# The first row strips of a two-pass graph kernel: loads released one panel later, and the first flip put behind the last panel's

## Chip, cores and metric

One core of a Trainium2 chip. The metric is the device time of one launch in microseconds, lower is better. Everything is float32.

## What is computed

Two graph layers share one 5120 x 5120 matrix `adj`. Cut to what matters:

```python
h = relu(layernorm(x))                       # x is 5120 x 64
e = h scaled and multiplied by 64 x 64 weights, plus h
t = adj.T @ e                                # 5120 x 64
hh = adj @ t                                 # 5120 x 64
x1 = x + layernorm(hh) * gamma + beta + h
f = relu(layernorm(x1))
deg = adj.sum(axis=1) + 1
out = x1 + concat(f, (adj @ f) / deg) @ W.T
```

`adj` has 105 MB. `adj.T @ e` and `adj @ t` are done on one reading of it, `adj @ f` needs a second one, since `f` depends on all of the first.

## The kernel before

**First pass: 20 column panels.** Panel `i` is columns 256 i to 256 i + 255 of `adj`, all 5120 rows, loaded as five chunks of 1 MB (`L325`, from the SyncE queue alone) into five of the twenty places of the ring `big`. For a panel TensorE first runs `share` (80 matmuls at L435) to get this panel's part of `adj.T @ e`. VectorE flips each chunk in 32 x 32 blocks in place (`flip`, L807, five of 128x2048 a panel) as soon as `share` is through with it, and copies the sum out of PSUM (`panel_sum`, L827). TensorE turns it (`turn_t`, L447), ScalarE copies it into `t_sb` (16 copies at L667), and `add_panel` (L458 and L465) adds the panel's part of `adj @ t` from the flipped chunks. In step `i` TensorE runs `share(i)`, `add_panel(i-1)`, `turn_t(i)`; in the last step `turn_t(19)` comes ahead of `add_panel(18)`, and `add_panel(19)` follows the loop. `add_panel` of a panel adds to the semaphores `panel_used` and `rest_odd`: that is when the panel's places come free.

**Middle.** When all panels are used, VectorE and ScalarE copy the sums from PSUM (L862, L691), and the two layer norms follow until `f_sb` is there (L896, L898).

**Second pass: 50 strip pieces.** A piece is 2 MB of `adj` by rows. It lies in two neighbouring places of the same ring, so nine pieces (`SLOTS`) fit. Each is loaded by four DMAs of 512 KB, one for each 32 partitions: the SyncE queue has partitions 0 to 63 (L334), the ScalarE queue partitions 64 to 127 (L656, in `act_strips`); pieces 7 and 8 go by SyncE alone. Four of five pieces have rows of 2 KB, each fifth (4, 9, ...) has rows of 1 KB and so twice as many. VectorE flips a piece in place (`turn_piece`, L836, 128x4096), TensorE multiplies it with `f_sb` (L593, 16 matmuls a piece and 8 in each fifth), and the place is then loaded again with a later piece.

**What releases the first pieces.** `panels_before(n)` says how many panels must be used before the load of piece `n` may be issued. Before the change it is 17 for pieces 0 and 1, 18 for 2, 3 and 4, 19 for 5 and 6, 20 for 7 and 8. SyncE waits for that number ahead of the piece's DMAs, in one queue of instructions. ScalarE issues the pieces of number `i` at the end of step `i` of its own loop, behind this step's 16 copies and ahead of the next step's:

```python
for n in range(SLOTS):
    if n not in SP_ALONE and panels_before(n) == i:
        act_strips(n)
```

VectorE flips pieces 0 to 3 (`FIRST` = 4) before it copies the sums of the first pass, and the others after `f_sb` is written.

Of the kernel before, what the change touches and what calls it, by code (L numbers as in the profile page):

```python
# [16 lines left out]
def gnn_kernel(nc, x, adj, w_u, diag_u, par_u, w_i, diag_i, par_i, gamma, beta, w_l1, out):  # L17
# [5 lines left out]
    CHUNKS = TILES // CT  # L23
# [8 lines left out]
    PANELS = N // CW  # L32
# [18 lines left out]
    with ExitStack() as ctx:  # L51
# [57 lines left out]
        def piece(n):  # L109
            at = n % SLOTS * SLOT  # L110
            return big[:, at:at + SLOT].rearrange("p (b c) -> p b c", b=8 if n % HALVES < 4 else 16)
# [122 lines left out]
        def both(ap, n):  # L234
            return ap.unsqueeze(2).to_broadcast([P, n, E])
# [4 lines left out]
        def tiles(k):  # L240
            return slice(CT * k, CT * k + CT)
# [25 lines left out]
        def loaded(n):  # L267

            return sum(4 * 16 * (2 if m % HALVES == 4 and m // HALVES >= 8 else 1)
                       for m in range(n % SLOTS, n + 1, SLOTS))  # L270

        def panels_before(n):

            return PANELS - 3 + (2 * n + 1) // CHUNKS

        SP_ALONE = (7, 8)
        FIRST = 4
# [34 lines left out]
        @block.sync  # L312
        def _(sp):
            for k in range(CHUNKS):
                sp.dma_start(xs[:, tiles(k), :], x_v[:, tiles(k), :]).then_inc(x_full[k], 16)
            for s in range(ALL):
                i, R = s // CHUNKS, s % CHUNKS
                if s == 3 * CHUNKS:
                    sp.wait_ge(e_ready, CHUNKS)
                    sp.wait_ge(res_ready, CHUNKS)  # L320
                    sp.wait_ge(late_t, 1)
                if s >= RING and R == 0:
                    sp.wait_ge(panel_used, 4 * (i - 3))
                    sp.wait_ge(rest_odd, 2 * CB * (i - 3))
                sp.dma_start(natural(s), a_chunk[R][:, :, i * CW:(i + 1) * CW]).then_inc(full[s % RING], 16)  # L325
            for n in range(UNITS):
                if n < SLOTS:
                    sp.wait_ge(panel_used, 4 * panels_before(n))
                    sp.wait_ge(rest_odd, 2 * CB * panels_before(n))
                else:  # L330
                    sp.wait_ge(unit_used, n - SLOTS + 1)
                for g in range(4 if n in SP_ALONE else 2):
                    for dst, src in strips(g, n):
                        sp.dma_start(dst, src).then_inc(unit_full[n % SLOTS], 16)  # L334
            sp.wait_ge(obuf_ready, GROUPS)
            for n in range(0, 3):
                dst, src = last_rows(n)
                sp.dma_start(dst, src).then_inc(stored_last, 16)
            sp.wait_ge(stored[0], 64 * 4 + 128)
            sp.wait_ge(stored[1], 64 * 4 + 32)  # L340
            sp.wait_ge(stored_last, 16 * 6)
# [262 lines left out]
        def _(act):  # L604
# [43 lines left out]
            def act_strips(n):  # L648
                if n < SLOTS:
                    act.wait_ge(panel_used, 4 * panels_before(n))  # L650
                    act.wait_ge(rest_odd, 2 * CB * panels_before(n))
                else:
                    act.wait_ge(unit_used, n - SLOTS + 1)
                for g in range(2, 4):
                    for dst, src in strips(g, n):
                        act.dma_start(dst, src).then_inc(unit_full[n % SLOTS], 16)  # L656
# [83 lines left out]
        def _(dve):  # L740
            chain = [0]

            def link(ins):
                chain[0] += 1
                ins.then_inc(dve_chain, 1)
                dve.wait_ge(dve_chain, chain[0])
# [56 lines left out]
            def flip(i, R):  # L803
                s = i * CHUNKS + R
                dve.wait_ge(shared, s + 1)
                blocks = natural(s).rearrange("p q (b c) -> p q b c", c=BLK)
                dve.transpose(blocks, blocks).then_inc(flipped, 1)  # L807
# [15 lines left out]
            def panel_sum(i):  # L823
                dve.wait_ge(shared, (i + 1) * CHUNKS)
                if i:
                    dve.wait_ge(t_psum, i)
                dve.tensor_copy(tT[:, :], TT[:, 0:CW]).then_inc(tT_ready, 1)  # L827

            def turn_piece(n):
                dve.wait_ge(unit_full[n % SLOTS], loaded(n))  # L830
                parts = 2 if n == UNITS - 1 else 1
                w = (512 if n % HALVES < 4 else 256) // parts
                for c in range(parts):

                    blocks = piece(n)[:, :, c * w:(c + 1) * w].rearrange("p b (c k) -> p b c k", k=BLK)
                    dve.transpose(blocks, blocks).then_inc(unit_t_full, 1)  # L836

            for i in range(PANELS):
                for R in range(CHUNKS):
                    flip(i, R)  # L840
                    if R == (2 if i else 0):
                        panel_sum(i)
                if i == PANELS - 2:
                    turn_piece(0)
                if i == 12:
                    dve.wait_ge(res_full, 16 * 32)
                    for k in range(CHUNKS):
                        dve.tensor_reduce(res_mean[:, tiles(k)], res[:, tiles(k), :], AX, ALU.add).then_inc(dve_chain, 1)
                    chain[0] += CHUNKS
                    dve.wait_ge(dve_chain, chain[0])  # L850
                    link(dve.tensor_scalar(res_mean[:, :], res_mean[:, :], 1.0 / E, None, ALU.mult))
                    for k in range(CHUNKS):
                        dve.tensor_tensor(res[:, tiles(k), :], res[:, tiles(k), :], both(res_mean[:, tiles(k)], CT),
                                          ALU.subtract).then_inc(res_mid, 1)

            for n in range(1, FIRST):
                turn_piece(n)
            dve.wait_ge(panel_used, 4 * PANELS)
            dve.wait_ge(rest_odd, 2 * CB * PANELS)
# [100 lines left out]
```

## Time and profile before

| | us |
|---|---|
| median of 3 runs | 681.23 |
| lowest, highest | 679.58, 681.98 |
| the profiled execution's own time | 681.76 |
| its span on the core | 680.0 |
| TensorE busy | 604.5 (89%) |
| VectorE busy | 510.7 (75%) |
| ScalarE busy | 111.5 (16%) |
| DMA mean over the span | 316 GB/s |

Read the shares by stage, not over the whole: the first pass ends near 390 us, the middle near 413 us, and the second pass takes the rest. In the views below a name ending in q (SPq, ACTq) is a sequencer issuing DMAs. "share" under DMA is the mean busy share of the core's 16 DMA engines, which can read slightly over 1.

### The profile page before, as it was taken

What the parts mean: (1) busy time and instruction counts of PE and PEld (TensorE: products, weight loads), DVE (VectorE), ACT (ScalarE), POOL (GpSimd) and SP (SyncE); (2) the same over time, 40 slices, a digit from 0 to 9 for tenths busy, and PEclk for the clock granted to TensorE, in tenths of its full rate; (3) what the DMA queues carried; (4) which work ended last, traced back from release to release, by engine and by line L of the source; (5) the groups of instructions that cost most, each with busy time, mean ns of one, the idle gap of its engine ahead of it and who ended that gap; (6) DMA issues with size and microseconds to landing.
All of it is one profiled execution on the core that took longest, in us unless ns stands there. A gap on an engine that the chain in (4) does not pass through costs nothing. (4 is left out here: it accounts for less than half of the span.)

```text
span 680.0 us, 16169 instructions
## 1 busy us (share of the span) xinstructions
PE 604.5 (89%) x7390; PEld 381.0 (56%) x7390; DVE 510.7 (75%) x310; ACT 111.5 (16%) x389; POOL 56.2 (8%) x79
## 2 busy tenths in 40 slices
PE   5879999999999999999999899988787757878675
PEld 4646666666666666666655596644554534445342
DVE  8996666666666696666679789599998878778783
ACT  5212222222222222211114040000000000000000
POOL 2910000000000000000000022001101101010020
PEclk9999999999999999999998988989999999878898
DMA  9999999999999999999999999999999999999990
GB/s 241 349 349 349 342 342 343 338 341 343 337 325 321 297 294 294 288 293 292 299 227 236 297 264 227 369 365 374 358 360 362 360 357 359 357 359 353 362 310 8
DMA packets 178809, 214.90 MB, mean 316 GB/s; under 512 B 12572, under 2 KB 137252, under 8 KB 178740
## 3 DMA queue, kind: packets, MB, share of 16 engines
q1 hardware_dynamic: 142912, 160.76, 76.0%
q10 hardware_dynamic: 34260, 51.79, 23.8%
q0 software_dynamic: 1568, 1.31, 0.6%
q8 instruction: 58, 0.95, 0.6%
q14 instruction: 11, 0.09, 0.0%
HBM read 211.21 MB, written 1.31 MB: 313 GB/s over the span
## 5 line engine op out<-in xcount | busy, mean ns | idle before, releaser
L807 DVE STREAM_TRANSPOSE big<-big 128x2048 f32<-128x2048 f32 x100 | 223.8, 2284 | 97.2 <-PE TT L435 97.2
L836 DVE STREAM_TRANSPOSE big<-big 128x4096 f32<-128x4096 f32 (+1 forms) x51 | 220.1, 4344 | 32.4 <-DMA big<-in_adj_dram 32.3
L593 PE MATMUL H<-big,e_sb 128*64 128x256 f32 (+1 forms) x1440 | 196.1, 429 | 49.0 <-DVE big L836 46.4
L593 PEld LDWEIGHTS H<-big,e_sb 128*64 128x64 f32 x1440 | 110.2, 146 | 130.6 <-DVE big L836 48.4
L435 PE MATMUL TT<-big,e_sb 128*64 128x256 f32 x1600 | 178.6, 382 | 4.6 <-DMA big<-in_adj_dram 3.5
L458 PE MATMUL H<-big,t_sb 32*64 32x512 f32 x2560 | 177.9, 590 | 0.0
L435 PEld LDWEIGHTS TT<-big,e_sb 128*64 128x64 f32 x1600 | 114.7, 138 | 60.7 <-DMA big<-in_adj_dram 5.2
L667 ACT COPY t_sb<-TR 32x126 f32<-32x126 f32 x320 | 81.7, 255 | 271.9 <-PE TR L447 267.6
L465 PE MATMUL H<-big,t_sb 32*64 32x256 f32 x1280 | 105.2, 375 | 3.2 <-issue 3.2
L458 PEld LDWEIGHTS H<-big,t_sb 32*64 32x64 f32 x2560 | 92.3, 131 | 18.6 <-DVE big L807 6.2
L465 PEld LDWEIGHTS H<-big,t_sb 32*64 32x64 f32 x1280 | 50.0, 131 | 56.7 <-issue 28.3
L721 ACT COPY t_sb<-TT 128x256 f32<-128x256 f32 x10 | 3.7, 373 | 190.5 <-issue 140.4
L372 POOL TENSOR_TENSOR cen<-cen,res 128x512 f32<-128x512 f32 x3 | 4.2, 1426 | 364.4 <-DVE cen L878 364.4
L385 POOL DMA_DIRECT2D out_dram<-obuf x32 | 17.4, 552 | 189.4 <-DVE obuf L924 189.1
L917 DVE TENSOR_TENSOR o<-TR,rdeg 128x256 f32<-128x256 f32 x10 | 4.1, 409 | 17.8 <-PE TR L575 17.8
L447 PEld LDWEIGHTS TR<-fold,tT 128*64 128x64 f32 x160 | 6.3, 136 | 9.7 <-issue 6.9
L404 PE MATMUL H<-ident,big 128*128 128x128 f32 x20 | 4.5, 365 | 8.1 <-ACT big L623 8.1
L827 DVE COPY tT<-TT 128x256 f32<-128x256 f32 x20 | 8.4, 421 | 4.0 <-PE TT L435 4.0
L727 ACT COPY big<-H 128x512 f32<-128x512 f32 x8 | 4.7, 586 | 38.2 <-PE H L593 38.2
L447 PE MATMUL TR<-fold,tT 128*64 128x64 f32 x160 | 9.0, 234 | 1.9 <-DVE tT L827 1.9
L575 PE MATMUL TR<-w2T,big 128*128 128x64 f32 x80 | 10.0, 268 | 0.0
L575 PEld LDWEIGHTS TR<-w2T,big 128*128 128x128 f32 x80 | 9.7, 192 | 0.0
(130 smaller groups left out, 195.7 us busy)
## 6 DMA issues: line engine op xcount, KB each, us to landing
big<-in_adj_dram SPq DMA_DIRECT2D x100, 1024.0 KB, 12.2
big<-in_adj_dram SPq DMA_DIRECT2D x100, 512.0 KB, 17.5
big<-in_adj_dram ACTq DMA_DIRECT2D x92, 512.0 KB, 17.5
big<-in_adj_dram SPq DMA_DIRECT2D x8, 256.0 KB, 15.2
big<-in_adj_dram ACTq DMA_DIRECT2D x8, 256.0 KB, 15.2
big<-in_x_dram SPq DMA_DIRECT2D x5, 256.0 KB, 5.8
res<-cen ACTq DMA_DIRECT2D x16, 64.0 KB, 5.8
out_dram<-obuf POOLq DMA_DIRECT2D x32, 32.0 KB, 5.4
```

The lines of the kernel that those rows point to most:

```text
L385: pool.dma_start(out_main[R // 4, R % 4, j], obuf[BLK * j:BLK * j + BLK, R % 2, :, :])\
L435: mm = pe.matmul(TT[a:a + HALF, 0:CW], e_sb[:, CT * R + q, :], natural(s)[:, q, :], start=(R == 0 and q < 2), stop=(R == CHUNKS - 1 and q ...
L447: mm = pe.matmul(TR[HALF * a:HALF * a + HALF, n * E:(n + 1) * E], tT[:, n * P + HALF * a:n * P + HALF * a + HALF], fold[:, :], start=True, ...
L458: return pe.matmul(H[r][HALF * a:HALF * a + HALF, :], t_sb[p, i % 2, b, :], main[p, a, :, b * BLK:(b + 1) * BLK], start=(i == 0 and b == 0 ...
L465: return pe.matmul(H[4 + r // 2][HALF * a:HALF * a + HALF, n:n + 256], t_sb[p, i % 2, b, :], rest[p, :, b * BLK:(b + 1) * BLK], start=(i = ...
L575: mm = pe.matmul(TR[:, (4 + n) * E:(4 + n + 1) * E], nT[:, R % 2, n * P:(n + 1) * P], w2T[:, :], start=True, stop=True)
L593: mm = pe.matmul(H[R % 2][a:a + HALF, rows_in], f_sb[:, column_tile(v, c), :], piece(n)[:, :, c * BLK:(c + 1) * BLK], start=(j == 0 and c ...
L667: cp = act.copy(t_sb[BLK * g:BLK * g + BLK, i % 2, q:CB:G, 0:E - 1], of_q)
L727: act.copy(nT[:, R % 2, :].rearrange("p (s j k) -> p s j k", j=4, s=4), H[R % 2][:, :].rearrange("p (j s k) -> p s j k", j=4, s=4)).then_i ...
L807: dve.transpose(blocks, blocks).then_inc(flipped, 1)
L827: dve.tensor_copy(tT[:, :], TT[:, 0:CW]).then_inc(tT_ready, 1)
L836: dve.transpose(blocks, blocks).then_inc(unit_t_full, 1)
```

## The change

Pieces 0 and 1 wait for 18 used panels in place of 17, like pieces 2, 3 and 4. The flip of piece 0 on VectorE moves from behind the flips of panel 18 to behind those of panel 19. Nothing is added or removed.

```diff
         def panels_before(n):
 
-            return PANELS - 3 + (2 * n + 1) // CHUNKS
+
+            return max(PANELS - 2, PANELS - 3 + (2 * n + 1) // CHUNKS)
...
                     flip(i, R)
                     if R == (2 if i else 0):
                         panel_sum(i)
-                if i == PANELS - 2:
-                    turn_piece(0)
...
-            for n in range(1, FIRST):
+            for n in range(FIRST):
                 turn_piece(n)
```

Lines from the first hunk on have a number higher by one in the changed kernel (L807 is L808, L836 is L837, L656 is L657), and lower by one behind the second.

VectorE, from the flips of panel 17 to the first copy of the middle (L807 flips a chunk, L836 a piece, L827 is the panel sum), before:

```order
L807 STREAM_TRANSPOSE big<-big 128x2048 x5
L827 COPY tT<-TT 128x256
L807 STREAM_TRANSPOSE big<-big 128x2048 x2
L836 STREAM_TRANSPOSE big<-big 128x4096
L807 STREAM_TRANSPOSE big<-big 128x2048 x3
L827 COPY tT<-TT 128x256
L807 STREAM_TRANSPOSE big<-big 128x2048 x2
L836 STREAM_TRANSPOSE big<-big 128x4096 x3
L862 COPY big<-H1 128x512
```

and in the changed kernel:

```order
L808 STREAM_TRANSPOSE big<-big 128x2048 x5
L828 COPY tT<-TT 128x256
L808 STREAM_TRANSPOSE big<-big 128x2048 x5
L828 COPY tT<-TT 128x256
L808 STREAM_TRANSPOSE big<-big 128x2048 x2
L837 STREAM_TRANSPOSE big<-big 128x4096 x4
L861 COPY big<-H1 128x512
```

The single piece flip between two panels has joined the three that stand ahead of the middle.

ScalarE's instructions from the loads of step 17 to the last load of step 18, with the semaphores waited for (L656 is a load of a quarter of a piece, 32x16x256 one with rows of 1 KB), before:

```order
L656 DMA big<-in_adj_dram 32x8x512 [waits rest_odd,panel_used]
L656 DMA big<-in_adj_dram 32x8x512
L656 DMA big<-in_adj_dram 32x8x512 [waits rest_odd,panel_used]
L656 DMA big<-in_adj_dram 32x8x512
L667 COPY t_sb<-TR 32x2x63 [waits rest_odd,panel_used,t_psum]
L667 COPY t_sb<-TR 32x2x63 x15
L656 DMA big<-in_adj_dram 32x8x512 [waits rest_odd,panel_used]
L656 DMA big<-in_adj_dram 32x8x512
L656 DMA big<-in_adj_dram 32x8x512 [waits rest_odd,panel_used]
L656 DMA big<-in_adj_dram 32x8x512
L656 DMA big<-in_adj_dram 32x16x256 [waits rest_odd,panel_used]
L656 DMA big<-in_adj_dram 32x16x256
```

and in the changed kernel, from the last copies of step 18 to the first of step 19:

```order
L668 COPY t_sb<-TR 32x2x63 x15
L657 DMA big<-in_adj_dram 32x8x512 [waits rest_odd,panel_used]
L657 DMA big<-in_adj_dram 32x8x512
L657 DMA big<-in_adj_dram 32x8x512 [waits rest_odd,panel_used]
L657 DMA big<-in_adj_dram 32x8x512
L657 DMA big<-in_adj_dram 32x8x512 [waits rest_odd,panel_used]
L657 DMA big<-in_adj_dram 32x8x512
L657 DMA big<-in_adj_dram 32x8x512 [waits rest_odd,panel_used]
L657 DMA big<-in_adj_dram 32x8x512
L657 DMA big<-in_adj_dram 32x16x256 [waits rest_odd,panel_used]
L657 DMA big<-in_adj_dram 32x16x256
L668 COPY t_sb<-TR 32x2x63 [waits rest_odd,panel_used,t_psum]
```

The four loads that stood between the copies of steps 17 and 18 have joined the six between those of steps 18 and 19, which makes ten there.

## Rows read from the trace of the kernel before

**Rows 1.** Busy time, granted clock and DMA in stretches of the second pass.

```profile
440.00:520.00 80.00, 67.00 (x530) 40.11 (x526) 76.43 (x27) 3.25 (x7) 8.74 (x16) 0.98 1.07 364
520.00:600.00 80.00, 60.02 (x446) 35.38 (x442) 63.79 (x24) 2.50 (x5) 6.53 (x12) 0.96 1.07 358
```

**Rows 2.** The trace's waits over the whole span: us, times, longest.

```profile
DVE big L836 <- DMA big<-in_adj_dram: 32.3, 23, 3.9
...
PE H L465 <- issue: 3.2, 2, 1.7
```

**Rows 3.** VectorE in order of time (start, length, what, idle before it).

```profile
340.32 6.70 DVE L807 STREAM_TRANSPOSE big<-big 128x2048 f32<-128x2048 f32 x3 [6.05 <-PE TT L435]
...
356.00 4.45 DVE L836 STREAM_TRANSPOSE big<-big 128x4096 f32<-128x4096 f32 x1 [3.94 <-DMA big<-in_adj_dram]
361.19 2.31 DVE L807 STREAM_TRANSPOSE big<-big 128x2048 f32<-128x2048 f32 x1 [0.74 <-PE TT L435]
...
373.65 13.06 DVE L836 STREAM_TRANSPOSE big<-big 128x4096 f32<-128x4096 f32 x3
390.46 1.29 DVE L862 COPY big<-H 128x512 f32<-128x512 f32 x2 [3.75 <-PE H L465]
```

**Rows 4.** TensorE in order of time, steps 18 and 19 and the last panel.

```profile
338.37 8.80 PE L435 MATMUL TT<-big,e_sb 128*64 128x256 f32 x80
...
357.50 0.64 PE L465 MATMUL H<-big,t_sb 32*64 32x256 f32 x2 [1.55 <-issue]
358.07 0.45 PE L447 MATMUL TR<-fold,tT 128*64 128x64 f32 x8
358.35 10.49 PE L435 MATMUL TT<-big,e_sb 128*64 128x256 f32 x80
...
369.75 1.11 PE L458 MATMUL H<-big,t_sb 32*64 32x512 f32 x16
...
385.37 0.43 PE L465 MATMUL H<-big,t_sb 32*64 32x256 f32 x3 [1.66 <-issue]
```

**Rows 5.** Stretches with a panel's `add_panel`, a clock drop, and DMA idle.

```profile
329.30:338.10 8.80, 8.80 (x196) 5.18 (x194) 4.83 (x3) 0.00 (x0) 0.00 (x0) 1.00 0.98 309
360.00:362.00 2.00, 2.00 (x12) 1.20 (x10) 1.25 (x2) 1.89 (x8) 0.00 (x0) 0.50 1.03 257
414.00:416.00 2.00, 2.00 (x22) 1.29 (x20) 2.00 (x1) 0.00 (x0) 0.00 (x0) 1.00 0.45 101
416.00:418.00 2.00, 2.00 (x22) 1.28 (x20) 1.93 (x6) 0.00 (x0) 0.00 (x0) 1.00 0.40 91
```

**Rows 6.** DMA queues (q1 SyncE, q10 ScalarE), 361 to 367 us, then 386 to 395.

```profile
DMA packets 669, 1.28 MB, mean 213 GB/s; under 512 B 45, under 2 KB 45, under 8 KB 669
...
q1 hardware_dynamic: 669, 1.28, 107.4%
...
DMA packets 1672, 3.24 MB, mean 360 GB/s; under 512 B 98, under 2 KB 98, under 8 KB 1670
...
q10 hardware_dynamic: 834, 1.61, 52.2%
```

**Rows 7.** First DMA of each queue in the second burst, us from issue to landing.

```profile
big<-in_adj_dram SPq DMA_DIRECT2D x1, 512.0 KB, 5.0
big<-in_adj_dram ACTq DMA_DIRECT2D x1, 512.0 KB, 10.1
```

**Rows 8.** Issues and copies in order of time: ScalarE, then SyncE.

```profile
358.57 3.21 ACT L667 COPY t_sb<-TR 32x126 f32<-32x126 f32 x12 [15.68 <-PE TR L447]
361.59 0.32 ACTq L656 DMA_DIRECT2D big<-in_adj_dram  x1
...
362.94 7.33 ACTq L656 DMA_DIRECT2D big<-in_adj_dram  x3
370.39 4.30 ACT L667 COPY t_sb<-TR 32x126 f32<-32x126 f32 x16 [7.52 <-PE TR L447]
...
358.22 3.47 SPq L334 DMA_DIRECT2D big<-in_adj_dram  x6
...
390.43 9.08 SPq L334 DMA_DIRECT2D big<-in_adj_dram  x8
```

## The prediction

> **What bounds the kernel now.** I read the stages first, then the waits, then VectorE, TensorE, ScalarE and the DMA queues in order of time around the change. In the second pass the DMA engines never rest: a busy share of 1.07 at 364 and 358 GB/s, while VectorE falls from 76.4 of 80 us busy to 63.8 and TensorE stays under 67 of 80 [rows 1]. VectorE's 32.3 us of waits for a piece to land are in line with that [rows 2]. So from about 418 us on the end is set by the transfers: 41 pieces remain there, 86 MB, and at 358 to 364 GB/s that is 236 to 240 us, up to about 656; the rest up to 680 is the slow first places, the stores and the tail. What moves the start of that stream moves the end; what VectorE or TensorE gain in it does not.
>
> What starts the stream? The queues ran dry at about 415 us, with all nine places full (DMA share 0.45 and 0.40 from 414 to 418), and began again only as TensorE was through with piece 0 [rows 5]. Piece 0 needs `f_sb`, and that needs the middle, which starts when TensorE has added the last panel and VectorE has flipped pieces 0 to 3: 390.46 us, of which VectorE had waited 3.75 us for TensorE [rows 3]. So the number to follow is this start of the middle. A delay of it is a delay of the end, one for one.
>
> **What the change takes away.** Pieces 0 and 1 are 8 DMAs of 512 KB, 4.2 MB. Before, they filled the time from 338 to about 358 us. That time is now empty of loads, since the panels have all been read by then.
>
> VectorE's early flip costs 4.45 us and 3.94 us of waiting [rows 3]. I cost its removal at nothing: it ended at 360.45, and the next flip of a panel waited 0.74 us more for TensorE. TensorE's own work hides it; without that cover it would have cost up to 8.4 us.
>
> TensorE lost time in this stretch, though. A panel's `add_panel` takes 8.80 us undisturbed [rows 5]. That of panel 17 ran from 347.17 (the end of `share(18)`) to 358.07, 10.9 us, with a gap of 1.55 us that no semaphore ended ("issue") [rows 4]. Right behind it the granted clock stood at 0.50, the 1.2 GHz level [rows 5], and `share(19)` took 10.49 us in place of 8.80 [rows 4]. The whole trace has two such gaps at this line [rows 2], so none in the steps beside panel loads; the other one (1.66 us) falls in the last panel, again beside piece loads. I take it that the gap comes from the pieces in flight and that the clock fell after the gap. Then panel 17 is used at 355.9, not 358.1 (2.1 us), and `share(19)` gives back 1.7 us: 3.8 us, bounds 0 (the gap stays) and 3.8.
>
> So in the changed kernel: `share(19)` 356.2 to 365.0, `turn_t(19)` to 365.6, `add_panel(18)` to 374.4. Panel 19's flips start 1.95 us behind its `share` as in step 18 (338.37 to 340.32) and are through near 370. TensorE and VectorE would both be ready early.
>
> **What it adds: a queue of ten behind which ScalarE waits.** Two things in the rows price this.
>
> First, the two queues do not share from the start. From 361 to 367 us only SyncE's queue moved, at 213 GB/s, although ScalarE had issued from 361.59 [rows 6, 8]. With both at work they moved 360 GB/s, half each [rows 6]. In the burst at 358 the first SyncE DMA landed at 358.22 + 5.0 = 363.2, the first of ScalarE at 361.59 + 10.1 = 371.7, 8.5 us later [rows 7, 8]. One queue has partitions 0 to 63, the other 64 to 127. The Trainium skill (SBUF — State Buffer, section "Door 1: The DMA port swizzle") has partitions 32 apart on one port and those 64 apart on the other of the pair, so SyncE's DMAs alone reach 8 of 16 ports; the 213 against 360 GB/s agree with it.
>
> Second, a queue takes only so many. ScalarE's first five were taken at once and the sixth held it until 362.94 + 7.33 = 370.27, 1.4 us before the first one landed; the next step's copies started then, at 370.39 [rows 8]. (SyncE got eight away from 390.43 in 9.08 us, also held back.) Whether the limit is five DMAs or somewhat under 2048 rows (four of 256 and two of 512 are 2048), the tenth of ten has to wait for the fifth to go.
>
> The sum: SyncE issues at 356.1, its first lands at 361.1. ScalarE's first lands 8.5 us later, 369.6. At half of 360 GB/s a DMA of 0.524 MB takes 2.9 us. The fifth lands at 369.6 + 4 x 2.9 = 381.2 and frees the sequencer 1.4 us before that, 379.8. Only then can the copies of step 19 start. The last `add_panel` needs two of their four groups, half of 4.30 us: 382.0, where TensorE had been ready at 374.4. It has then idled 7.6 us, the clock will be low for a while (the one stretch seen cost 1.7 us) and the last panel takes 8.8 + 1.7 = 10.5 us, up to 12.2 with a gap as in the profile: **392.5 to 394.2**.
>
> VectorE has its own date. Piece 3's last quarter is ScalarE's eighth DMA: 369.6 + 7 x 2.9 = 389.9, a little sooner (389.4) since SyncE's DMAs with 1 KB rows leave ScalarE more. Its flip of 4.4 us ends at **393.8**. Before, all four were flipped at 386.7, 3.7 us ahead of need.
>
> Both dates lie at 393 to 394 against 390.46. I take 394.2: the middle starts 3.8 us later.
>
> **Why the 4.2 MB are not paid again.** Nine pieces, 18.9 MB, must be in by the time piece 0 is used. From 357.3: 8.5 us on one queue (1.8 MB), then both until ScalarE's 14 DMAs (7.3 MB) are through, some 41 to 43 us with the 1 KB rows, to about 408, then SyncE alone with the last 2 MB at 213 GB/s: about 418. The stream starts again at 417.5 + 3.8 = 421.3. There are some 3 us of slack, about as before. Only the empty and half-used stretches are filled. If it failed, the cost is up to 4.2 MB at 360 GB/s, 11.7 us less the 2.5 us idle.
>
> The profiled execution took 681.76, 0.53 over the median. 681.76 + 3.8 = 685.6 by its own time, 685.0 by the median. Forecast: **685.0 us**.
>
> **Rivals.**
> - *The two queues share from the moment ScalarE issues.* The Trainium skill (DMA: Bandwidth & Descriptors, section "Queues, rings and completion order") has each DMA engine go round robin between its rows at each packet; the trace does not agree for the first 6 us of the burst. In the rows' terms: ScalarE's first lands 5.0 us behind its issue at 359.4, 364.4, so all its dates are 5.2 us sooner: last panel from 376.8 to 387.3 or 389, piece 3 flipped at 388.6 to 389. The middle starts at 389, 1.5 us sooner: 679.8 to 681, within the noise. Against it stands the same delay in the burst at 341. With its neighbours (part of the delay, part of the clock) 0.20.
> - *Faster.* If ScalarE gets all ten away without being held and piece 3 is in by 382, the 3.8 us of TensorE pass through: 677.4. It decides at the queue's limit, and the row of 7.33 us speaks against it; also 8.4 MB at 360 GB/s take 23.3 us from 357.3, so 380.6 is the very soonest. 0.09.
> - *ScalarE's queue waits for all that SyncE could issue.* Seven DMAs at 213 GB/s are 17.2 us in place of 8.5: everything 9 us later, less what runs faster afterwards: middle 11 us late, 692. In both bursts it started after about four, so 0.06.
> - *The lost 4.2 MB are paid*, places not full at 421: 3.8 plus up to 9, 689 to 693. 0.09.
> - *The delay as summed*, 2.1 to 7 us: 0.56.
>
> Slower 0.71, within 0.3% (2 us, about what a measurement of this kernel can tell from no change) 0.20, faster 0.09. The range: below to 680.5 for the sharing rival, above to 690.5 for a longer low clock or part of the backlog.
>
> **What would show it.** No 1.55 us gap near 356 and `share(19)` at 8.8 us; no loads between 339 and 356; ScalarE's ten issues stretching to about 380 and its copies behind them; TensorE idle 7 to 8 us ahead of the last panel, put down to ScalarE's `t_sb`; four flips in a row, each waiting for its piece; L861 at about 394; DMA busy again at 421. I am wrong if ScalarE's first DMA lands soon after its issue, if the tenth is taken early, or if the dip of DMA near 418 is gone and the end moves more than the middle.

## The result and the profile after

The changed kernel is slower: 690.8 us in the median of 4 runs against 680.4 of before (a fourth run has joined the three of 681.23), a ratio of 1.0153 with a 95% interval of 1.0096 to 1.0209. In a second series it was 688.8 against 679.21, ratio 1.0157 (1.0129 to 1.0184). The forecast was 685.0 (680.5 to 690.5). It is slower, as forecast, and the queue in front of the middle built up as written; the size, 3.8 forecast and 10.4 measured, did not come.

TensorE of the changed kernel in order of time, the rows that answer to [rows 4]:

```profile
356.31 8.80 PE L436 MATMUL TT<-big,e_sb 128*64 128x256 f32 x80
365.64 0.45 PE L448 MATMUL TR<-fold,tT 128*64 128x64 f32 x8 [0.53 <-DVE tT L828]
384.50 2.01 PE L459 MATMUL H<-big,t_sb 32*64 32x512 f32 x16 [9.08 <-ACT t_sb L668]
```

There is no instruction gap near 356, and `share(19)` takes 8.80 us. Then TensorE stands still for 9.08 us ahead of the last panel, for ScalarE's copies. ScalarE shows why (answers to [rows 8]):

```profile
359.53 0.36 ACTq L657 DMA_DIRECT2D big<-in_adj_dram  x1
359.93 0.62 ACTq L657 DMA_DIRECT2D big<-in_adj_dram  x1
360.64 21.47 ACTq L657 DMA_DIRECT2D big<-in_adj_dram  x8
382.23 3.20 ACT L668 COPY t_sb<-TR 32x126 f32<-32x126 f32 x12 [21.42 <-issue]
```

Eight of the ten issues take 21.47 us, and the copies of step 19 start as the tenth is off. VectorE waits for each piece in turn (answers to [rows 3]):

```profile
374.48 4.45 DVE L837 STREAM_TRANSPOSE big<-big 128x4096 f32<-128x4096 f32 x1 [4.49 <-DMA big<-in_adj_dram]
380.73 4.45 DVE L837 STREAM_TRANSPOSE big<-big 128x4096 f32<-128x4096 f32 x1 [1.80 <-DMA big<-in_adj_dram]
386.11 4.45 DVE L837 STREAM_TRANSPOSE big<-big 128x4096 f32<-128x4096 f32 x1 [0.93 <-DMA big<-in_adj_dram]
391.04 4.45 DVE L837 STREAM_TRANSPOSE big<-big 128x4096 f32<-128x4096 f32 x1 [0.49 <-DMA big<-in_adj_dram]
395.41 1.25 DVE L861 COPY big<-H 128x512 f32<-128x512 f32 x2
```

The middle starts at 395.4. The stretches of the same kernel, with granted clock, DMA share and GB/s as the last three columns (answers to [rows 1, 5]):

```profile
340.00:356.00 16.00, 16.00 (x260) 9.78 (x256) 11.53 (x6) 2.86 (x12) 0.00 (x0) 1.00 0.00 1
384.00:386.00 2.00, 1.50 (x16) 0.67 (x24) 1.18 (x1) 1.88 (x9) 0.00 (x0) 0.50 1.08 314
406.00:412.00 6.00, 6.00 (x53) 6.00 (x51) 5.96 (x10) 2.98 (x5) 3.24 (x3) 0.93 1.07 224
414.00:424.00 10.00, 8.55 (x52) 5.06 (x54) 9.93 (x15) 0.00 (x0) 1.37 (x2) 0.63 1.07 215
440.00:520.00 80.00, 70.50 (x547) 43.06 (x544) 71.50 (x28) 2.68 (x6) 7.95 (x15) 0.96 1.07 358
520.00:600.00 80.00, 56.51 (x404) 31.64 (x400) 61.95 (x20) 2.87 (x6) 5.12 (x10) 0.94 1.06 356
```

Three things are to be seen. No loads from 340 to 356. The clock at 0.50, its 1.2 GHz level, as TensorE starts again after its idle time. And what the forecast did not have: from 406 to 424 the DMA engines are busy at 1.07 and yet move only 224 and 215 GB/s in the two stretches shown, with no dry stretch where the kernel before had shares of 0.45 and 0.40 [rows 5]. The nine places are full only at 424.8, after piece 0 is used (422.1). Nor was the time before it all at the full rate. The queues from 382 to 388 us:

```profile
DMA packets 1278, 1.88 MB, mean 313 GB/s; under 512 B 51, under 2 KB 673, under 8 KB 1278
q10 hardware_dynamic: 639, 1.24, 70.5%
q1 hardware_dynamic: 639, 0.64, 37.0%
```

Each queue moves 639 packets, but SyncE's carry half the bytes: it is at piece 4 with its rows of 1 KB while ScalarE still has rows of 2 KB. From 390 to 398 it is the other way round, 314 GB/s.

### The profile page after: what moved, and what is told of

The parts are those of the page before. It is cut to its first block and busy times, and to the rows that moved or that the text cites. A ratio compares the mean times of both kernels' runs of the same rounds, so it can differ in the third digit from the quotient of the medians.

```text
span 691.1 us, 16169 instructions
## 1 busy us (share of the span) xinstructions
PE 601.2 (87%) x7390; PEld 374.9 (54%) x7390; DVE 510.8 (74%) x310; ACT 111.0 (16%) x389; POOL 56.2 (8%) x79
## 5 line engine op out<-in xcount | busy, mean ns | idle before, releaser
L808 DVE STREAM_TRANSPOSE big<-big 128x2048 f32<-128x2048 f32 x100 | 223.7, 2284 | 102.5 <-PE TT L436 102.4
L837 DVE STREAM_TRANSPOSE big<-big 128x4096 f32<-128x4096 f32 (+1 forms) x51 | 220.6, 4348 | 40.9 <-DMA big<-in_adj_dram 40.9
L466 PE MATMUL H<-big,t_sb 32*64 32x256 f32 x1280 | 102.6, 376 | 0.0
## 6 DMA issues: line engine op xcount, KB each, us to landing
big<-in_adj_dram SPq DMA_DIRECT2D x8, 256.0 KB, 14.7
```

The source lines that it names most:

```text
L466: return pe.matmul(H[4 + r // 2][HALF * a:HALF * a + HALF, n:n + 256], t_sb[p, i % 2, b, :], rest[p, :, b * BLK:(b + 1) * BLK], start=(i = ...
```

## The experiments

The expectations weigh theories against each other. Theory M: the end follows the start of the middle. Theory F: it follows the time at which the nine places are full (the fill). Rule R: the stream starts again at the later of the two dates. O and C, about the pace of the stream, are explained in their expectations.

Dates below are from each kernel's profiled execution: **mid** is VectorE's first copy of the middle, **used** SyncE's first issue of piece 9 (it waits for the use of piece 0), **full** the time by which the 18.9 MB of nine pieces have moved (summed over the packets of the trace; where the stream overlaps, the last piece lands somewhat later), **GB/s** the mean from 450 to 640 us. The ratio is to the kernel before on the same chip, with its 95% interval.

| kernel | mid | used | full | GB/s | ratio |
|---|---|---|---|---|---|
| before, first profile | 390.5 | 416.0 | 416.1 | 360 | |
| before, again | 385.7 | 412.6 | 413.6 | 366 | 1.0016 (0.9981, 1.005) |
| flip only | 388.5 | 413.6 | 414.7 | 363 | 0.9987 (0.9966, 1.0008) |
| release only | 403.5 | 429.5 | 429.8 | 367 | 1.0236 (1.0183, 1.029) |
| change, first profile | 395.4 | 422.1 | 424.8 | 356 | 1.0153 (1.0096, 1.0209) |
| change, again | 394.1 | 419.7 | 422.4 | 354 | 1.0157 (1.0129, 1.0184) |
| half of the change | 388.0 | 413.9 | 416.8 | 357 | 1.0079 (1.0053, 1.0106) |
| change, low half first | 395.3 | 421.1 | 422.4 | 361 | 1.0108 (1.008, 1.0136) |
| change, 7 and 8 shared | 396.5 | 422.0 | 422.9 | 360 | 1.0089 (1.0056, 1.0122) |
| change, two flips | 383.6 | 419.7 | 423.0 | 353 | 1.0146 (1.0098, 1.0195) |
| before, middle late | 393.7 | 421.4 | 415.0 | 366 | 1.0104 (1.0056, 1.0153) |
| attempt a | 384.0 | 411.5 | 413.2 | 362 | 0.9994 (0.9966, 1.0022) |
| attempt b | 390.4 | 416.1 | 418.0 | 356 | 1.0048 (1.0018, 1.0079) |
| attempt c | 383.5 | 416.4 | 418.3 | 357 | 1.0088 (1.005, 1.0126) |
| change, restart held | 395.0 | 425.6 | 424.8 | 352 | 1.0221 (1.0188, 1.0253) |
| half, restart held | 388.3 | 419.0 | 418.3 | 353 | 1.0149 (1.0115, 1.0183) |
| before, one queue late | 386.0 | 411.6 | 413.3 | 334 | 1.0414 (1.038, 1.0448) |

**Flip only.** `turn_piece(0)` behind panel 19, the release left at 17.

> Only the flip of piece 0 moves behind panel 19; pieces 0 and 1 are still released at 17 used panels. All theories: the flip stood in idle time of VectorE, so nothing happens: four flips in a row end by about 388 (panel 19's flips at 373.7 less nothing, plus 4 x 4.35 = 391 at the latest), the middle starts 390.5 to 391.5 and the time is 0 to +1 us of before. If the flip's place was what cost time in the change, this shows several us slower.

No difference, as expected: the flip's place costs nothing.

**Release only.** The other half: the release at 18, the flip between panels.

> Only the release of pieces 0 and 1 moves to 18 used panels; VectorE still flips piece 0 between panels 18 and 19. VectorE then stands still until piece 0 has landed (about 373, from 352), the chunks of panel 19 are flipped only from 378 on, to 389, and TensorE can add panel 19 only behind that, to about 398 to 399. The middle starts 8 us later than before and the places fill as in the changed kernel (425): by the rule that the later of both decides (use of piece 0 at about 425), +11 to +13 us against before, a little slower than the changed kernel. So the flip's move is what makes the late release bearable, and gives 1 to 3 us.

VectorE stood still 21.07 us for piece 0, with panel 19's chunks queued behind it:

```profile
372.55 4.45 DVE L836 STREAM_TRANSPOSE big<-big 128x4096 f32<-128x4096 f32 x1 [21.07 <-DMA big<-in_adj_dram]
```

The middle came at 403.5, the median 16 us above before. I had expected 11 to 13 us. So the flip's move is needed with the late release and gives more than the 1 to 3 us expected: by the ratios about 5 us.

**The change again.**

> The changed kernel once more, for a second profile. Theory F (fill): the end follows the time at which the nine places are full (424.8 us in the first profile, with no idle DMA before it); theory M (middle): it follows the start of the middle (395.0). Both say +8 to +11 us over before. What differs: the curve of bytes moved lagged before's by 7.6 us at 430 us and by 10.1 at the end. If that growth of 2.5 us belongs to the change, it comes again; if it is the spread between executions (687.8 to 692.9), it comes smaller or not at all.

The same time, and again the slow pace, 354 GB/s.

**Half of the change.**

```diff
-            return max(PANELS - 2, PANELS - 3 + (2 * n + 1) // CHUNKS)
+            return 17 if n == 0 else max(PANELS - 2, PANELS - 3 + (2 * n + 1) // CHUNKS)
```

> Half of the change: piece 0 is released at 17 used panels as before, piece 1 at 18; the flip of piece 0 behind panel 19 as in the change. ScalarE then has eight loads at the end of step 18, not ten, and 2.1 MB fewer are late. Theory F and M both: the queue lets the last of them go near 372 to 375, in time for TensorE (375), so the idle time ahead of the last panel goes from 9.1 us to under 3; piece 3 is in about 5.8 us sooner (385), the middle starts at 390 to 391. M: then the time is that of before, 0 to +1 us. F: the places are full at 417 to 420, a little later than piece 0 is used: +1 to +4 us.

TensorE's wait fell to 3.08 us:

```profile
376.99 1.12 PE L459 MATMUL H<-big,t_sb 32*64 32x512 f32 x16 [3.08 <-ACT t_sb L668]
```

This is the run that parts the theories. Its middle (388.0) and its use of piece 0 (413.9) stand where they do with the flip alone (388.5, 413.6), and yet it is slower than before by 0.53 to 1.06%: 5.4 us by the ratio, where theory F had 1 to 4 and theory M at most 1. So the middle is not the whole of it: releasing 2.1 MB one panel later has a price of its own. Its places are full 2.1 us later than with the flip alone (416.8 against 414.7), which is less than what it costs.

**Change, low half first.** SyncE issues partitions 0 to 63 of pieces 7 and 8 first.

```diff
-                for g in range(4 if n in SP_ALONE else 2):
+                for g in range(2):
...
+                if n == SP_ALONE[-1]:
+                    for m in SP_ALONE:
+                        for g in range(2, 4):
```

> The changed kernel, but SyncE issues partitions 0 to 63 of pieces 7 and 8 first and partitions 64 to 127 of both behind them. Theory F: from 406 to 414 us both queues wrote to partitions 64 to 127 and moved 209 GB/s together; now the two queues write to different halves until ScalarE's part is through, about 350 GB/s, the fill ends about 3 to 4 us sooner (near 421), DMA stops falling to 209 while both queues are at work, and the time is 3 us less than the changed kernel's, up to 4. Theory M: the middle starts as before at 395 and nothing changes, 0 us. A third theory, that the 209 GB/s came from the source rows or from TensorE and VectorE reading, expects the low rate to stay.

Queues of the changed kernel from 408 to 412 us, then of this one from 406 to 410:

```profile
DMA packets 427, 0.84 MB, mean 209 GB/s; under 512 B 18, under 2 KB 18, under 8 KB 427
q10 hardware_dynamic: 216, 0.43, 55.2%
q1 hardware_dynamic: 211, 0.41, 52.3%
```

```profile
DMA packets 738, 1.41 MB, mean 353 GB/s; under 512 B 48, under 2 KB 48, under 8 KB 738
q1 hardware_dynamic: 381, 0.74, 55.6%
q10 hardware_dynamic: 357, 0.68, 50.2%
```

Both queues are at work in both, half each, and the sum is 209 or 353 GB/s. What differs is where they write: in the changed kernel SyncE is at partitions 64 to 127 of piece 7 while ScalarE is at the same partitions of piece 6 (counted in the packets). So it is the half of the partitions, not the number of queues, that sets the rate. The Trainium skill (SBUF — State Buffer, "Door 1: The DMA port swizzle") says that two partitions 64 apart lie on different ports; the two sums agree. The time fell on the same chip by 2.3 us in the medians and 3.3 by the ratios (1.0157 to 1.0108; the intervals just overlap). That this comes from a sooner fill, as theory F says, is not shown: the places are full at 422.4, 2.4 us sooner than in the change's first profile, but at the very time of its second. What differs from both is the pace behind it, 361 against 356 and 354.

**Change, 7 and 8 shared.** `SP_ALONE = ()`, ScalarE's quarters issued behind its square root.

> The changed kernel, with pieces 7 and 8 split between the two queues like the others; ScalarE issues its quarters of them behind its square root in the middle. Theory F: there is no stretch left with one queue or one half of the partitions (18 us at 209 GB/s before), the places are full near 416 to 418 in place of 424.8, ahead of the use of piece 0 (420 to 422): the time is 4 to 6 us under the changed kernel's, +4 to +6 against before, and the DMA dip just before the stream starts again is back. Theory M: 0.

Ratio 1.0089: of some 10.7 us, 6 are left (from ratios of two series). But the date that was to move did not: I had expected full places at 416 to 418, and they were full at 422.9, as in the change (424.8 and 422.4), since ScalarE's share of pieces 7 and 8 ran alone from 414 on (206 GB/s to 420, 174 from 418 to 422). Here too the pace is 360.

**Change, two flips ahead of the middle,** ScalarE's pieces 2 to 6 behind the copies of step 19.

> The changed kernel, with ScalarE issuing only pieces 0 and 1 at the end of step 18 and pieces 2 to 6 behind the copies of step 19, and VectorE flipping only pieces 0 and 1 ahead of the middle. So neither the queue's limit nor pieces 2 and 3 can hold the middle: TensorE's 9 us of idle time ahead of the last panel go and the middle starts at 384 to 387 in place of 394 to 395. Theory M (the end follows the middle one for one): 8 to 9 us faster than the changed kernel, so about 0 against before. Theory F (the end follows the time at which the nine places are full, near 423 to 425): the fill does not care for the middle, 0 to 2 us faster than the changed kernel, +8 to +10 against before.

This test did not do what it was for. VectorE did start its copies at 383.6, but ScalarE was held by its queue again, one step later, and its own copies of the middle started only at 392.25:

```profile
370.72 21.43 ACTq L657 DMA_DIRECT2D big<-in_adj_dram  x7
392.25 1.07 ACT L692 COPY big<-H 128x512 f32<-128x512 f32 x2 [22.73 <-issue]
```

Piece 0 was used at 419.7, as in the change, so both theories give what was measured. It says only that ten issues in a row hold ScalarE here too; the row shows the last seven.

**Before, middle late.** Two more flips of piece 3, which undo each other, ahead of the middle.

> The kernel before with two more flips of piece 3 ahead of the middle (they undo each other, so the data are the same): VectorE comes to the middle about 5 us late, loads and queues are untouched. Rule R, the stream starts again at the later of two dates, places full (415) and piece 0 used (416 before, now 421): +4.5 to +5.5 us. Rule F alone (only the fill counts): 0 to +1 us, since the places are full at 415 as before. Rule M says the same as R here; half of the change (the fill late, the middle not) has already spoken against M alone.

```profile
414.00:416.00 2.00, 0.62 (x4) 0.50 (x5) 1.97 (x7) 0.00 (x0) 0.00 (x0) 0.50 0.14 40
416.00:421.00 5.00, 5.00 (x32) 2.82 (x30) 5.00 (x5) 0.00 (x0) 0.00 (x0) 0.62 0.01 3
```

The places are full at 415 and the DMA engines idle until piece 0 is used at 421.4. The ratio of 1.0104 is 7.1 us, and piece 0 is used 7.3 us later than in the mean of the two profiles of before and that of the flip alone (416.0, 412.6, 413.6). So a late middle costs time when it comes last, and about one for one as far as this can tell: the interval of the ratio is 3.8 to 10.4 us, and against the profile of before on the same chip (412.6) the delay is 8.8 us. I had expected 4.5 to 5.5 us because I measured the delay against the first profile of before alone.

**Before, again.**

> The kernel before once more, for a second profile. In the profiles so far the second pass moved 360 to 363 GB/s between 450 and 640 us in five kernels (before, flip alone, low half first, share late, the first attempt) and 353 to 357 in five others (the changed kernel twice, half of the change, two flips, the second attempt). Theory P1, the pace belongs to the kernel: this is at 360 again. Theory P2, it falls by chance in each execution: anything from 353 to 363. Time 0 against before.

Its profile is 7.6 us shorter in span than the first (672.4 against 680.0), and not only in pace:

```profile
355.57 0.64 PE L465 MATMUL H<-big,t_sb 32*64 32x256 f32 x2 [0.79 <-issue]
356.43 8.80 PE L435 MATMUL TT<-big,e_sb 128*64 128x256 f32 x80
```

The gap is 0.79 us where the first profile had 1.55 [rows 4], the clock does not drop, and the middle starts 4.8 us sooner. Executions of this one kernel ran from 673.8 to 686.3 us on that chip.

The gap itself is no accident. All six profiles with pieces 0 and 1 both released at 17 have it, with 0.79 to 1.55 us (before twice, flip only, middle late, one queue late, attempt b), and none of the eleven others. The clock drop behind it stands in the first profile of before alone.

**Attempts at a faster kernel.** a: piece 0 released at 17 and the rest at 18, ScalarE's loads spread behind copies that TensorE needs, 7 and 8 shared, three flips ahead. b: the same with pieces 0 and 1 at 17. c: both at 18, two flips ahead.

> An attempt at a kernel faster than both. Piece 0 released at 17 used panels, piece 1 and on at 18; ScalarE issues 0 at step 17, 1 and 2 at step 18, 3 and 4 at step 19, 5 and 6 behind its first copies of the middle, 7 and 8 behind its square root, always behind the copies that TensorE needs; three pieces flipped ahead of the middle. Theory F: full places near 408 to 410, the middle at 385 to 386 (no hold, no gap at 356), piece 0 used near 411: 3 to 6 us faster than before. Theory M: 4 to 5 us faster. If it is not faster, a hold of ScalarE in the middle has taken it.

> The same with pieces 0 and 1 both released at 17 used panels, as before the change: ScalarE issues 0 and 1 at step 17, 2 at step 18. The places are full earlier still, but the instruction gap near 356 and the clock drop behind it should be back, so panel 18's use is 2 us and the last panel's 3 to 4 us later than in the other: middle at 388 to 389. Since the places would be full long before (near 405), both theories say the middle decides here: 1 to 3 us faster than before, and slower than the other by 2 to 3 us.

> The changed kernel's release of both pieces at 18 used panels, and every other cost taken away: ScalarE issues 0 and 1 at step 18, 2 to 4 behind the copies of step 19 (its queue lets the last go at about 380, ahead of its next copies at 384), 5 and 6 behind its first copies of the middle, 7 and 8 behind the square root; two pieces flipped ahead of the middle. Rule R: the middle starts at 384 and f is ready at 406 to 407; the places are full at 412 to 415, which now decides: 1 to 3 us faster than before, if the pace of the second pass is the same. If the late release of 4.2 MB has a cost of its own beyond ScalarE's hold and the half-used stretch at the end of the fill, this kernel is slower than before by it.

None beats the kernel before, where I had expected 1 to 6 us. a equals it, with the earliest use of piece 0 of all (411.5) and nothing for it in the end; its places were full at 413.2, not at 408 to 410. b has no earlier middle (390.4). c does not keep its early middle: four loads behind the square root held ScalarE 8 us ahead of squares that VectorE needs, and piece 0 was used at 416.4.

**The pace: restart held, and one queue late.** Up to here the pace from 450 to 640 us was 353 to 357 GB/s in the six profiles in which the places were full 1.9 us or more behind the use of piece 0, and 360 to 367 in the eight others, where it was 1.7 us or less. The line between them was drawn afterwards. Two kernels wait for pieces 7 and 8 on both queues ahead of piece 9; one makes ScalarE's part of piece 9 in the kernel before wait for a second used piece.

```diff
+                if n == SLOTS:
+                    for m in (SLOTS - 2, SLOTS - 1):
+                        act.wait_ge(unit_full[m], loaded(m))
```

```diff
-                    act.wait_ge(unit_used, n - SLOTS + 1)
+                    act.wait_ge(unit_used, n - SLOTS + (2 if n == SLOTS else 1))
```

> The changed kernel, with one wait more on both queues: the first load into a used place (piece 9) also waits until pieces 7 and 8 have landed. Theory O (offset): in the changed kernel one queue is still busy with the last of the fill as the stream starts again, so the two queues run with an offset against each other and the stream moves 353 to 357 GB/s in place of 360 to 367; started together they keep 360 or more. The wait costs 2 to 4 us at the start (stream from 426), the pace gives back about 3 us over 240: 0 to -1 us against the changed kernel, and 360 GB/s or more from 450 to 640 us. Theory C (chance): the pace does not follow the start; 353 to 367 as it falls, and the time is 2 to 4 us over the changed kernel's.

> The same wait in the kernel with half of the change (piece 0 released at 17, piece 1 at 18), whose profile had 357 GB/s. Theory O: 360 or more, the stream starts near 419 in place of 414 (SyncE alone until then), cost 1 to 2 us, gain 3: 1 to 2 us faster than half of the change, +2 to +4 against before. Theory C: 1 to 2 us slower than half of the change.

> The kernel before, with ScalarE's part of piece 9 waiting for two used pieces in place of one, so that the stream starts with SyncE's queue 3.5 us ahead. At the start this costs about 1.4 us (3.5 us at 213 in place of 360 GB/s). Theory O: the offset stays and the pace from 450 to 640 us falls to 353 to 357, +4 to +5 us in all. Theory C: +1 to +1.5 us, pace 360 to 367 as in the two profiles of before.

The first two came out as neither theory wrote: by the ratios 4.4 us slower than the change and 4.8 slower than its half, where theory C gave 2 to 4 and 1 to 2, and with the pace at 352 and 353. I counted for each kernel the bytes still to come in ScalarE's queue less those in SyncE's, every 20 us from 430 on (from the packets). In these two it is 0.2 to 0.3 MB, so the wait did not keep the queues together: both issued within 0.1 us, and SyncE's pulled ahead all the same. Why is not shown. In the third it is 1.1 to 2.5 MB, and never closes:

```profile
450.00:640.00 190.00, 139.77 (x976) 79.14 (x974) 142.74 (x49) 6.42 (x14) 13.02 (x24) 0.90 1.07 334
```

One wait of 3.45 us on one queue has cost 28 us: the stream runs at 334 GB/s from 450 to 640, and its last five pieces take 35.9 us in place of 28.5. Its queues from 443 to 449 us, and those of the kernel before, again, in the same stretch:

```profile
DMA packets 1260, 1.86 MB, mean 311 GB/s; under 512 B 50, under 2 KB 663, under 8 KB 1259
q10 hardware_dynamic: 630, 1.22, 70.1%
q1 hardware_dynamic: 629, 0.63, 36.2%
```

```profile
DMA packets 1910, 2.15 MB, mean 359 GB/s; under 512 B 79, under 2 KB 1654, under 8 KB 1909
q10 hardware_dynamic: 943, 1.07, 53.7%
q1 hardware_dynamic: 948, 1.06, 53.3%
```

With an offset, SyncE has a piece with rows of 1 KB while ScalarE has one with 2 KB; packets go one for one, and 630 of each move 311 GB/s. Without it both have the same kind, and the sum is 359. From these two rates an estimate: of five pieces (10.5 MB) 6.3 MB at 311 and the rest at 359 make 329 GB/s; 334 were measured.

The smaller offsets order most of the profiles: 0.02 to 0.08 MB for 360 to 367 GB/s (before twice, flip only, release only, shared, middle late), 0.1 to 0.3 for 352 to 357 (change again, half, two flips, b, c, both held ones). Three don't fit: low half first (0.12, 361), a (0.17, 362), and the change's first profile (0.01, 356). So a large offset slows the stream. For a small one the same rates give an estimate: 0.2 MB are 1 us of unlike rows, twice in five pieces (29 us), each at 13% less, so about 0.9%. The half of the change lost 1.7% of pace against the flip alone. That the offset makes all of the change's slow pace is not shown.

## Why the prediction was wrong

**What bounds it: half right.** The end is set by the stream, and a later use of piece 0 makes it later: the middle late alone costs 1.04%. But the use of piece 0 is not the only thing. The half of the change leaves it where it was and costs 0.79%.

**TensorE's gift of 3.8 us: half right, and mis-sized.** The gap of 1.55 us goes with the early release, as forecast. The clock drop, which made 1.7 of the 3.8 us, was in the first execution of before and in no other. The base was off with it: the four profiles that run the code of before up to the middle, or move the flip alone, have it at 390.5, 385.7, 388.5 and 386.0. The middle of 394.1 to 395.4 is 4 to 10 us late against these and 7.1 by the means, not 3.8. All sums stood on the one profile at hand, whose own middle was the latest of the four.

**The queue of ten: the mechanism right, its last date in part luck.** The tenth issue ended at 382.1 (forecast 379.8), and the last panel started at 384.5 (382.0) after 9.08 us idle (7.6), 2.5 us late. It took 10.2 us with the clock low; the 394.2 that I took had 12.2, with a gap that did not come. The two misses cancel: the middle came at 395.4. Four flips in a row, each waiting for its piece, ended at 395.5 (393.8). Piece 0 was used at 422.1, 6.1 us later than in the first profile of before (416.0). The 421.3 of the sum is near only because it counts from 417.5, when the DMA engines were at work again, and not from that issue.

**"Why the 4.2 MB are not paid again": wrong, and this is the step that failed.** It put the cost of the late bytes at nothing: places full at about 418, 3 us ahead of the stream, so only the middle counts. The rival that they are paid had 0.09 and 689 to 693 us, where the result lies, and the sign that I had named for it came too: the dip of DMA is gone and the end moved more than the middle. The places were full at 424.8 and 422.4, behind the use of piece 0 (422.1 and 419.7), and the half of the change, in which piece 0 is used as early as with the flip alone, costs 0.79% (5.4 us) for 2.1 MB. Three things were missing in the sum of 418:

- What SyncE has left for the end is 18.9 - 1.8 - 14.7 = 2.4 MB, not 2; at 213 GB/s that makes 419.
- Both queues were to run at 341 to 358 GB/s until 408. From 380 to 388 and 390 to 398 they moved 317 and 314, with rows of 1 KB on one and 2 KB on the other: an estimate from these, against 355, is 2 us.
- Pieces 7 and 8 are SyncE's alone, all 128 partitions, and from 407 to 413 its quarters above partition 64 met ScalarE's on the same half: 210 GB/s, an estimate of 2.5 us. With these two added the estimate is about 424. The code told me which half each DMA writes; I used it for the start of the burst and not for its end.

**The pace: a term that the sum put at nothing.** I took 358 to 364 GB/s as given for the 86 MB of the stream. The times in us by which so many pieces had moved (counted in the packets; "before" is the mean of its two profiles and the flip alone, "change" of its two) show how much of the loss arises there:

| | used | 11 pieces | 45 pieces | 34 between |
|---|---|---|---|---|
| before | 414.1 | 428.3 | 628.0 | 199.7 |
| change | 420.9 | 436.2 | 639.7 | 203.5 |
| flip only | 413.6 | 428.1 | 628.3 | 200.2 |
| half of the change | 413.9 | 429.3 | 632.4 | 203.1 |
| change, low half first | 421.1 | 436.2 | 637.1 | 200.9 |
| change, 7 and 8 shared | 422.0 | 436.0 | 637.5 | 201.5 |

Of 11.7 us between the change and before, 6.8 are there when piece 0 is used, 1.1 come by the eleventh piece, and 3.8 in the pace of the next 34. Of the 4.1 us between the half and the flip alone, 0.3, 0.9 and 2.9. So in these profiles the late fill delays the start of the stream by little more than 1 us; most of the price of the late bytes comes behind it. The low half first and the sharing do not gain by the eleventh piece, but in the pace. The offset test shows that such a loss can come from how the two queues stand to each other at the start; but the two profiles of before, 366 and 360 GB/s, show that part of the spread falls by chance, and the profiled executions of low half first and of 7 and 8 shared were the slowest of their runs (688.4 and 688.5 against medians of 686.5). What ties the pace to the late release stays open.

Of the 10 us, then, 6 to 7 belong to the later middle (6.8 by the dates; 6 are left when pieces 7 and 8 are shared) and 3 to 5 to the late bytes, mostly as a slower stream. The intervals of the ratios used here are 4 to 8 us wide, so these shares are no finer than that.

## What to carry to other kernels

Where a stream of transfers sets the end, write down both dates that let it start, data used and places full, carry the partitions and the row size of each DMA through to the last one of the fill, and compare the pace behind it too: it can cost more than the start. Before moving loads behind each other in a compute engine's queue, count how many it takes before it holds the engine, and what stands behind them. And take the spread at the very spot from more than one execution: two profiles of one kernel had its middle 4.8 us apart here.

## What the runs showed of the hardware

- The rate went with the half of the partitions written, not with the number of queues: one queue on one half 213 GB/s, both on the same half 209, on different halves 353 to 360. The DMA engines' busy share was 1.07 at 210 GB/s as at 366, so it does not tell the two apart.
- Of ten loads of 512 KB in a row on ScalarE's queue the first five were taken at once. The seventh was through at 369.6, when the first had moved (369.2), the tenth at 382.1, when the fifth had (381.5), and TensorE idled 9.08 us for it.
- Two queues with different row sizes went packet for packet (630 and 629, 639 and 639), so one with 1 KB rows beside one with 2 KB rows made 311 to 313 GB/s in place of 359. An offset of 3.45 us at the start of a stream was still there at 640 us and cost 28 us.
